# Rotary and latent attention: three bfloat16 parts against two float16 parts, two heads in the halves of the array, the maximum's score first

## What was changed

In the rotary and the latent layer (not in the decay layer) q and k are split into two float16 parts, and three products of parts make 48 rows of contraction. Even heads of a group lie on partitions 0 to 63 and odd heads on 64 to 127, so a score's matmul uses one half of the array's rows. The order of the maximum's heads is turned (`h ^ 1`), so that the two scores of one step lie in different halves, and the maximum's score is issued ahead of the exponential's. The maximum is added in two rows instead of three. Powers of two that bring q and k into float16's range are worked out at the start of each of the two layers. The parts' middle pass on ScalarE and the last one on GpSimd go; each group's load is four DMAs of 48 rows instead of two of 96.

```diff
+    PART = BF16 if decay else F16
+    NP, ROWS, MS, WRITES = (3, 96, 4, 3) if decay else (2, 48, 2, 2)
+    SIDES = 1 if decay else 2
...
-        QS = sb("QS", [99, NV, 2, 8, S], BF16)
-        KS = sb("KS", [99, NV, 2, 8, S], BF16)
+        rr = sb("rr", [P, RING, S], F32) if decay else None
+        parts = sb("parts", [P, RING, NP, S], PART)
+        if decay:
+            QS = sb("QS", [99, NV, 2, 8, S], BF16)
+            KS = sb("KS", [99, NV, 2, 8, S], BF16)
+        else:
+            QS = sb("QS", [64 + 50, 1, 2, 4, S], F16)
+            KS = sb("KS", [64 + 50, 1, 2, 4, S], F16)
...
+            if not decay:
+                eng.tensor_tensor(parts_of(nb, j)[:, 1, :], fc[:, j % 2, :], parts_of(nb, j)[:, 0, :],
+                                  ALU.subtract).then_inc(r1_done, 1)
+                return
...
+        def head(of, v, c, hh, cols, rows):
+
+            if decay:
+                return of[0:rows, v, c, hh, cols]
+            return of[64 * (hh % 2):64 * (hh % 2) + rows, v, c, hh // 2, cols]
+
+        def tile_and_head(a):
+
+            qt, h = divmod(a, 4)
+            return (qt, h) if decay else (qt, h ^ 1)
+
+        EXP_ROWS = 99 if decay else 50
...
+                if not decay:
+                    twice = src_parts[:, 0:1, :].to_broadcast([P, 2, S])
+                    sp.dma_start(rows[:, 0:2, :], twice if o == "k" else src_parts[:, 0:2, :]).then_inc(written, 16)
+                    last = 1 if o == "k" else 0
+                    sp.dma_start(rows[:, 2:3, :], src_parts[:, last:last + 1, :]).then_inc(written, 16)
+                    return
...
                     for o, to in (("k", KS), ("q", QS)):
+                        if not decay:
+                            rows = rows_of(nb, o, c, v).rearrange("p (i a t) -> p a i t", a=2, t=S)
+                            for side in range(2):
+                                sp.dma_start(to[64 * side:64 * side + 48, 0, c, h0 // 2:h0 // 2 + 2, :],
+                                             rows[:, side, h0 // 2:h0 // 2 + 2, :]).then_inc(grp_loaded[grp], 16)
+                            continue
...
+                if not decay:
+                    for side in range(2):
+                        sp.dma_start(QS[64 * side + 48:64 * side + 50, 0, c, h0 // 2:h0 // 2 + 2, :],
+                                     mT[4 * side:4 * side + 4, :]).then_inc(rows_loaded, 16)
+                    return
...
+                c, (qt, h) = grp // 2, tile_and_head(a)
                 hh = 4 * (grp % 2) + h
-                pe.matmul(psA[:, A_BANK[k], :], QS[0:96, 0, c, hh, qt * P:(qt + 1) * P],
-                          KS[0:96, NV - 1, c, hh, :], start=True, stop=True).then_inc(a_ready, 1)
+                pe.matmul(psA[:, A_BANK[k], :], head(QS, 0, c, hh, slice(qt * P, (qt + 1) * P), ROWS),
+                          head(KS, NV - 1, c, hh, slice(0, S), ROWS), start=True, stop=True).then_inc(a_ready, 1)
...
                 if not decay:
-                    last = pe.matmul(psB[:, s % 2, :], KS[:, 0, c, hh, keys], QS[:, 0, c, hh, :], start=True, stop=True)
+                    last = pe.matmul(psB[:, s % 2, :], head(KS, 0, c, hh, keys, EXP_ROWS),
+                                     head(QS, 0, c, hh, slice(0, S), EXP_ROWS), start=True, stop=True)
...
+                if not decay and name == "xT1":
+                    pe.wait_ge(w_tops, 2)
+                    pe.transpose(psB[0:2, 0, 0:P], wtop[:, :], ident[:, :]).then_inc(tops_turned, 1)
+                if not decay and name == "k0":
+                    pe.wait_ge(ones2_set, 1)
+                    pe.wait_ge(tops_masked, 1)
+                    pe.matmul(psB[:, 1, 0:2], ones2[:, :], diag[:, :], start=True, stop=True).then_inc(tops_spread, 1)
...
             def body(tag, b):
                 for s in range(64):
                     grp, o = divmod(s, 16)
-                    exp_scores(b, s)
+                    if decay:
+                        exp_scores(b, s)
                     for ahead, of, a in groups(s, tag, A_AT):
                         max_scores(b + ahead, of, a)
+                    if not decay:
+                        exp_scores(b, s)
...
+                    if not decay and tag == "pre":
+                        act.wait_ge(scales_ready, 1)
                     if biased:
-                        ins_ = act.activation(f[:, slot, :], psM[:, m, :], ACT.Identity, bias=kb[:, n:n + 1])
+                        ins_ = act.activation(f[:, slot, :], psM[:, m, :], ACT.Identity, bias=kbs[:, n:n + 1],
+                                              scale=sc[:, 0:1])
+                    elif not decay:
+                        ins_ = act.activation(f[:, slot, :], psM[:, m, :], ACT.Copy, scale=sc[:, slot:slot + 1])
...
+                if i and decay:
                     middle_part(0, i - 1)
...
+                                   scale=scale if decay else unscale[:, 0:1]).then_inc(exp_done, 1)
...
+                            if decay and MIDDLE_AT[j] == s:
                                 middle_part(b + 1, j)
...
+                    place = 2 * (h % 2) + h // 2
+                    dve.tensor_reduce(mx[:, grp % 2, place, qt:qt + 1], psA[:, A_BANK[k], :], AX.X, ALU.max).then_inc(a_done, 1)
...
+                    sides = mx[:, grp % 2, :, :].rearrange("p (a i) t -> p a (i t)", a=2)
+                    dve.tensor_scalar(mp[:, :, 0, :], sides, -1.0 / ONES_ROW, None, ALU.mult).then_inc(ms_done, 1)
+                    dve.wait_ge(ms_done, n * MS + 1)
+                    dve.scalar_tensor_tensor(mp[:, :, 1, :], sides, -1.0 / ONES_ROW, mp[:, :, 0, :], ALU.mult,
+                                             ALU.subtract).then_inc(ms_done, 1)
+                    return
...
+            def scales():
+
+                dve.wait_ge(loaded_by["wk"], 16)
+                dve.tensor_reduce(wtop[:, 0:1], wk[:, :, :].rearrange("p c f -> p (c f)"), AX.X, ALU.max,
+                                  apply_absolute_value=True).then_inc(w_tops, 1)
+                other = wq[:, :, :].rearrange("p c f -> p (c f)") if project_q else kb[:, :]
+                dve.wait_ge(loaded_by["wq" if project_q else "kb"], 16)
+                dve.tensor_reduce(wtop[:, 1:2], other, AX.X, ALU.max, apply_absolute_value=True).then_inc(w_tops, 1)
+                dve.tensor_copy(identh[:, :], ident[:, :]).then_inc(identh_set, 1)
+                dve.wait_ge(tops_turned, 1)
+                link(dve.tensor_reduce(top2[:, :], psB[0:2, 0, 0:P], AX.X, ALU.max))
+                link(dve.tensor_scalar(top2[:, :], top2[:, :], 2.0 ** -60, None, ALU.max))
+                link(dve.tensor_scalar(top2[:, :].bitcast(I32), top2[:, :].bitcast(I32), 0x7F800000, None, ALU.bitwise_and))
+                dve.tensor_scalar(diag[:, :], ident[0:2, 0:2], top2[:, 0:1], None, ALU.mult).then_inc(tops_masked, 1)
+                dve.wait_ge(tops_spread, 1)
+                link(dve.tensor_copy(power[:, :], psB[:, 1, 0:2]))
+                if project_q:
+                    link(dve.reciprocal(inverse[:, :], power[:, :]))
+                    link(dve.scalar_tensor_tensor(unscale[:, :], power[:, 0:1], scale / 64.0, power[:, 1:2], ALU.mult, ALU.mult))
+                    dve.tensor_scalar(sc[:, :], inverse[:, :], 8.0, None, ALU.mult).then_inc(scales_ready, 1)
+                    return
...
+            if not decay:
+                scales()
             dve.wait_ge(loaded_by["tab"], 16)
+            if not (decay or project_q):
+                dve.tensor_scalar(tab[:, :, :], tab[:, :, :], 128.0, None, ALU.mult).then_inc(tab_scaled, 1)
+                dve.wait_ge(tab_scaled, 1)
...
+            nc.gpsimd.memset(onesrow[:, :], 1.0 if decay else ONES_ROW).then_inc(ones_set, 1)
...
+                            if decay and MIDDLE_AT[j] + 1 == s:
                                 last_part(pool, b + 1, j)
```

More of the change, by code:

```diff
@@ L49 @@
 XPLACES = 3
+ONES_ROW = 32768.0
 RANKED = [range(0, 1), range(1, 2), range(2, 4), range(4, 6), range(6, 8)]
@@ L1216, in mha_layer @@
     A_LAST = [max(i for i in range(-64, a) if A_BANK[i % 64] == A_BANK[a]) for a in range(64)]
-    ROW_DMAS = NV
+    ROW_DMAS = NV * SIDES
     PSLOTS = 3 if decay else 2
@@ L1285, in mha_layer @@
         mx, mr = sb("mx", [P, 2, 4, 4], F32), sb("mr", [P, 4, 4], F32)
-        mp, mT = sb("mp", [P, 4, 3, 4], BF16), sb("mT", [12, S], BF16)
+        if decay:
+            mp, mT = sb("mp", [P, 4, 3, 4], BF16), sb("mT", [12, S], BF16)
+        else:
+            mp, mT = sb("mp", [P, 2, 2, 8], F16), sb("mT", [8, S], F16)
+            identh = sb("identh", [P, P], F16)
+            ones2, diag, top2 = sb("ones2", [2, P], F32), sb("diag", [2, 2], F32), sb("top2", [2, 1], F32)
+            wtop, power, inverse = (sb(n, [P, 2], F32) for n in ("wtop", "power", "inverse"))
+            sc, unscale = sb("scales", [P, 2], F32), sb("unscale", [P, 1], F32)
         Osb, warm = sb("Osb", [P, S], F32), sb("warm", [P, 1], F32)
@@ L1291, in mha_layer @@
         rst = sb("rst", [P, 4, 6], F32)
```

(81 more changed lines are left out.)

11 lines of the change are left out of this document (removed).

## The computation

```python
# rotary (latent: q = x itself, k and v through a latent of 128, with biases, folded into one product)
q = q * cos + rotate_half(q) * sin
k = k * cos + rotate_half(k) * sin
scores = einsum('bqhd,bkhd->bhqk', q, k) * DH ** -0.5      # DH = 16
attn = softmax(scores, axis=-1)
out = einsum('bhqk,bkhd->bqhd', attn, v)
x = x + out.reshape(b, l, d) @ Wo
```

## The kernel as it stood

| | before |
|---|---|
| time, median of 3 runs | 3014.43 us (3014.25 to 3021.6) |
| the profiled execution, its own time | 3024.89 us |
| its span in the trace | 3023.2 us |
| TensorE (PE) busy | 2509.2 us, 83% |
| VectorE (DVE) busy | 2032.1 us, 67% |
| ScalarE (ACT) busy | 1600.2 us, 53% |
| GpSimd (POOL) busy | 848.6 us, 28% |

### Profiler output for the unedited kernel

How to read it: one execution, slowest core, us unless ns; L and a number is a source line. 1 busy time by engine, 2 the same in 40 slices (tenths; PEclk the granted TensorE clock), 3 DMA queues, 4 the chain that set the end, 5 groups by cost and what they waited for, 6 DMA issues and landing times. The chain is left out here.

```text
span 3023.2 us, 42513 instructions
## 1 busy us (share of the span) xinstructions
PE 2509.2 (83%) x13800; PEld 1267.1 (42%) x13800; DVE 2032.1 (67%) x5246; ACT 1600.2 (53%) x3058; POOL 848.6 (28%) x777
## 2 busy tenths in 40 slices
PE   4799999997566999999867687388779999996598
PEld 2344444444452343333256465255423333333365
DVE  5788888884638788888562444566388888874343
ACT  2477767676423766666652333345247677773122
POOL 0333322220332333222023310344333334412211
PEclk7799999999786999999978798599879999996799
DMA  7565565551254333332116101554343332323332
GB/s 242 176 189 178 177 184 169 165 167 48 73 179 133 106 95 94 107 95 85 36 65 202 48 1 69 175 201 179 113 123 118 94 95 85 107 63 122 103 127 87
DMA packets 217236, 368.48 MB, mean 122 GB/s; under 512 B 21803, under 2 KB 173102, under 8 KB 212282
## 3 DMA queue, kind: packets, MB, share of 16 engines
q1 hardware_dynamic: 201480, 316.35, 33.1%
q0 software_dynamic: 15536, 49.41, 4.7%
HBM read 189.05 MB, written 176.23 MB: 121 GB/s over the span
## 5 line engine op out<-in xcount | busy, mean ns | idle before, releaser
L1804 DVE CUSTOM_DVE_ANT_0 decay_junk<-decay_scores_q,decay_corr 128x512 bf16<-128x512 f32 x512 | 338.3, 685 | 114.7 <-PE decay_scores_q L1541 112.8
L1721 ACT ACTIVATE decay_probs<-decay_scores_k 128x512 f32<-128x512 f32 x512 | 294.6, 597 | 193.1 <-PE decay_scores_k L1560 156.9
L1807 DVE TENSOR_REDUCE rope_mx<-rope_scores_q 128x1 f32<-128x512 f32 x512 | 333.9, 685 | 90.3 <-PE rope_scores_q L1541 90.0
L1721 ACT ACTIVATE rope_probs<-rope_scores_k 128x512 f32<-128x512 f32 x512 | 294.5, 600 | 167.0 <-PE rope_scores_k L1554 165.8
L1807 DVE TENSOR_REDUCE latent_mx<-latent_scores_q 128x1 f32<-128x512 f32 x512 | 330.3, 684 | 69.5 <-PE latent_scores_q L1541 69.1
L1721 ACT ACTIVATE latent_probs<-latent_scores_k 128x512 f32<-128x512 f32 x512 | 294.7, 600 | 151.5 <-PE latent_scores_k L1554 149.7
L1541 PE MATMUL decay_scores_q<-decay_KS,decay_QS 96*128 96x512 bf16 x512 | 205.4, 402 | 36.6 <-DVE decay_mx L1804 22.9
L1541 PE MATMUL rope_scores_q<-rope_KS,rope_QS 96*128 96x512 bf16 x512 | 200.8, 394 | 21.6 <-DVE rope_mx L1807 12.1
L1541 PE MATMUL latent_scores_q<-latent_KS,latent_QS 96*128 96x512 bf16 x512 | 200.8, 394 | 20.8 <-DMA latent_QS<-latent_parts_dram 11.5
L1554 PE MATMUL latent_scores_k<-latent_QS,latent_KS 99*128 99x512 bf16 x512 | 196.7, 386 | 6.0 <-ACT latent_probs L1721 3.6
L1554 PE MATMUL rope_scores_k<-rope_QS,rope_KS 99*128 99x512 bf16 x512 | 196.8, 386 | 4.5 <-ACT rope_probs L1721 2.7
(11 more groups left out here) (428 smaller groups left out, 5360.1 us busy)
## 6 DMA issues: line engine op xcount, KB each, us to landing
decay_KS<-decay_parts_dram SPq DMA_DIRECT2D x64, 384.0 KB
decay_QS<-decay_parts_dram SPq DMA_DIRECT2D x64, 384.0 KB
decay_parts_dram<-decay_parts SPq DMA_DIRECT2D x56, 384.0 KB, 3.1
experts3x_w<-in_w_dram SPq DMA_DIRECT2D x16, 1024.0 KB, 10.2
weight_parts<-experts3x_w SPq DMA_DIRECT2D x8, 2048.0 KB, 7.3
experts4x_w<-weight_parts SPq DMA_DIRECT2D x8, 2048.0 KB, 8.2
decay_parts_dram<-decay_parts SPq DMA_DIRECT2D x56, 256.0 KB, 3.3
experts_xin<-dispatched SPq DMA_DIRECT2D x96, 128.0 KB
```

The source lines that it names most:

```text
L1721: act.activation(probs[:, (b * 16 + kk) % PSLOTS, h, :], psB[:, s % 2, :], ACT.Exp, scale=scale).then_inc(exp_done, 1)
L1804: dve.tensor_tensor_reduce(junk[:, a % 2, :], psA[:, A_BANK[k], :], corr[:, qt, :], 1.0, -3.0e38, ALU.mult, ALU.max, mx[:, grp % 2, qt, h: ...
L1807: dve.tensor_reduce(mx[:, grp % 2, qt, h:h + 1], psA[:, A_BANK[k], :], AX.X, ALU.max).then_inc(a_done, 1)
```

## On the chip

The edit hardly moved the run time (+0.46%).

| | before | after |
|---|---|---|
| median | 3016.33 us (13 runs, 3014.25 to 3021.6) | 3030.69 us (13 runs, 3018.76 to 3042.33) |
| the profiled execution, its own time | 3024.89 us | 3019.05 us |
| its span in the trace | 3023.2 us | 3017.3 us |

The ratio is 1.0046, with a 95% interval of 1.0031 to 1.0062. The forecast was 2920 us, 2865 to 2995. The profiled execution of after is among its fastest, 12 us under the median, and that of before is slower than all 13. So the two traces are compared step by step, not by their spans.

A forecast was written before the change was run, and what follows sets the result against it. TensorE was taken to set the pace in both layers, VectorE close behind. Overlapping scores take 103 us off and scale factors, net of shorter splitting, add 9: 3014 - 103 + 9 = 2920 us, range 2865 to 2995.

The forecast's parts named there:

- The step of the prediction that failed: Rotary and latent layers: a step's two scores run at once in the two row halves, taking 0.22 us off a step.
- the case that the halves do not overlap: Some 40 more turns in each of 16 sequences cost 0.09 us each: about 3082 us; chance of slower 0.12.
- the main sum: Whole kernel, with the scores overlapping: 3014 - 103 + 9 = 2920 us; chance of faster by over 0.3% 0.83.
- off the path: Rotary stretch of 130 us: ScalarE waits 40.8 us and so stays off the path.
- VectorE's 0.87 us a step: Rotary and latent steps: VectorE has about 0.87 us of work, which becomes the floor in rotary after a full overlap.
- TensorE's need without one score: Rotary layer: with a full overlap TensorE would need 0.86 us a step.
- a lump for unevenness: Three banks level only part of alternating heavy and light steps, so 0.95 us a step in rotary and 0.93 in latent.
- 5 us a layer: Scale factors add a chain of small operations ahead of each layer's first products; shorter splitting gives some back.

## Looking back

### Why the prediction was wrong

**The main cause: half-array scores cost nearly all that their overlap brings, in turns of the array and in clock.** The step of the prediction that failed took 0.22 us off every step of the layers for two scores that run at once in the two halves of the array's rows, and, after evening out light and heavy steps, expected 103 us of gain in all. They do run at once, and that is worth 126 us: the changed kernel with an immediate scale took 3001.66 us, and 3128.12 when both scores of a step lay in the same half (what the clock keeps back, one minus the mean granted clock times the span, is 28 us more in the latter, so an estimated 20 of the 126 are clock). But a kernel with the same parts, loads, order and immediate whose scores use the whole array, so that the two of a step don't overlap and a projection needs no turn, took 3024.13 us (each of its matmuls adds the scores of two heads, so it serves for its time alone). Going from it to half-array scores without the overlap in a step costs 104 us, which leaves 22 of the 126. The 104 us have two parts:

- *Turns, some 60 us.* A step with a projection goes from 1.31 to 1.60 us, because the projection starts 0.31 instead of 0.22 us after the last score, and the next score 1.06 instead of 0.86 us after the projection. Where the clock was granted in full or nearly so, the mean rotary step grew by 0.080 us and the latent one by 0.039; times 512 each that is 61 us. With the overlap such a step takes 1.38 us, still longer than the 1.30 of before.
- *Clock, some 45 us, an estimate.* The mean granted clock was 0.897 with the halves and 0.914 with the whole array, 62 us more kept back; at 0.6 to 0.9 us of time for each, as a comparison of the executions within a kernel gives for most kernels, 37 to 56 us. For the change itself it is 0.901 against 0.913, 38 us more, an estimated 23 to 33 us of time. In the two traces the loss lies inside the two changed layers: 28 us kept back there in the changed kernel, 3 in the one before. The prediction gave the clock no term. What in the halves lowers it was not tested.

**The price of a turn had been read from the wrong row.** For the case that the halves do not overlap, the prediction had added some 40 turns a sequence at 0.09 us each, the excess seen ahead of the sums of values. The number was near: the rotary trace has some 15 projections and 7 groups of fp32 transposes in a sequence, each with a turn before and behind it. But the excess on leaving, 0.20 us for a projection and about 0.12 for transposes, was not priced, and the main sum, with the overlap, had no turns at all. The sums of values, which work in 32 columns, had 0.31 in and 1.00 out in the kernel before and have 0.32 and 1.00 after: they behave as if they already turned the array, and only there is the gain whole, 1.53 to 1.32 us a step. The Trainium skill ("TensorEngine Tiling (Array Packing)", "Key Properties") says that changing the tiling mode, not just the tile, drains TensorE. This case's traces fit that, with 0.29 us for a projection on the whole array between half-array scores; the draining itself no row shows.

**ScalarE was not off the path.** The prediction called it so, for ScalarE waited 40.8 of 130 us, and gave the exponential's new scale no cost. A scale that is worked out at run time is a per-partition operand (the instruction reads one value for each partition from memory instead of carrying a constant), and with it the exponential takes 687 ns instead of 597. Put back to an immediate in the changed kernel, the time fell from 3030.69 to 3001.66 us, and the operand alone made the kernel before slower, 3031.27 against 3016.91 us. The Trainium skill ("ScalarE: Activation LUTs", "What ACT_TABLE_LOAD costs") puts such an operand at about 93 ns; here it is 90. So the operand is what turns a gain of 15 us into a loss of 14.

**VectorE's 0.87 us a step was not the floor.** It still waits 24.1 us for scores in a rotary stretch of 130 us, exactly as before. (TensorE's need without one score is 1.074 less 0.22, which is 0.85 us, where the prediction wrote 0.86; nothing hangs on it.) Steps of 1.32 and 1.38 us alternate with steps of scores alone; those gained 0.04 us instead of 0.22 (0.51 to 0.47), for the kernel before already issued them in 0.45 us when nothing held it up, faster than the 0.69 us of VectorE's reduction of a score. The prediction took 0.22 us off all steps and then a lump for unevenness; it should have sorted the steps by what they hold. Over 390 us the value steps give 20 us, the scores alone 4, and the other work takes 22.

**The sum as the runs give it**, in steps from one kernel to the next: from before to whole-array scores with the new parts, order and DMAs +8 us (3015.74 to 3024.13), turns and clock +104, overlap -126, operand +29 (3001.66 to 3030.69). Together about +15, the measured outcome. Each term holds in the place where it was taken, for the operand alone cost 14 us on the kernel before, 15 with whole-array scores (3024.13 to 3039.45) and 29 with half-array ones. With the operand in both, the half-array scores are worth 9 us and not 22. The first term was not taken apart. With the exponential's score ahead again the changed kernel took 3024.4 us, 6 us less, within the uncertainty.

**The start of each layer cost nothing**, where 5 us a layer had been estimated for the scale factors: from the layer's first instruction to its first exponential it is 57.9 us after against 59.1 before in the rotary layer, and 50.0 against 54.0 in the latent one, probably since the shorter splitting of the parts gives back more, which was not tested alone.

### What to carry to other kernels

Half-array matmuls that overlap pay where they follow each other or stand beside work that turns the array anyway; interleaved with whole-array work, each piece of that work pays for the turn (0.29 us for a projection here). Price a turn on both sides, into the work and out of it, count how many there are per step, and look at the granted clock of all executions before and after. And a constant that becomes a per-partition operand is a cost on each instruction that reads it: keep it an immediate where it is known. Folding the factor into something that is written rarely is another way, which no run tried.

### What the runs showed of the hardware

- Two matmuls of 48 and 50 rows in the two halves, 128 columns, 512 streamed, start together (within 10 ns) and both are recorded with the 0.39 us of one; a step with value sums is 0.21 us shorter for it (1.53 to 1.32).
- A turn costs 0.09 to 0.10 us into fp32 work of 128 rows by 128 columns and, behind a projection, 0.20 us out of it; behind four fp32 transposes it is about 0.12 (0.44 to 0.49 against 0.56 to 0.59). Sums in 32 columns and the maximum's transposes into 8 columns cost no more beside halves than beside whole-array scores: 0.30 to 0.32 us into them in both.
- A per-partition scale costs ScalarE 90 ns on a 128x512 exponential.
- Half-array scores lower the mean granted clock: 0.897 to 0.902 in four kernels with them, 0.913 to 0.916 in four without; the ranges of single executions, 0.892 to 0.904 and 0.910 to 0.918, don't meet. The loss lies inside the layers with such scores (28 us of full speed missing there in the changed kernel's trace, 3 in that of the kernel before). Why is open, and the idle time that halves leave is not ruled out: in the rotary stretch of 390 us TensorE was busy 359 us in the changed kernel and 366 with both scores of a step in one half, against 383 in the kernel before and 376 in the changed kernel with whole-array scores and the immediate.
